# Softmax attention: the causal mask added by VectorE in the row maximum instead of by a matmul, and the second query projection placed behind the last transposes of the probabilities

## The edit

The scores no longer get the mask from a matmul of the identity with the causal block. VectorE adds a mask row block to the scores, writes the masked scores to `probs` in SBUF and takes their maximum in the same instruction, one for each head; a memset of a small tile stands ahead of each pair. ScalarE's exponential reads `probs` in place of PSUM. Projections and transposes that reuse the score areas wait for the maximum (`lk["max"]`) and no longer for the exponential. The second query projection of the next turn stands behind the transposes of unit 3, and ScalarE's copies follow that order. In the first turn of a group the split of `wo` stands behind the transposes on both engines. `sq` holds one tile instead of two.

```diff
@@ TensorE, scores
                     for k, (x, z) in enumerate(((0, 0), (0, 1), (1, 0))):
-                            if k == 2:
-                                pe.matmul(out[:, (kb - 1) * P:kb * P], ident_r[:, :], causal_r[:, :], start=False, stop=False)
                         mm = pe.matmul(out, qT[x][:, h, tt * P:tt * P + P], keysT[z][:, 0:kb, :]...,
@@ TensorE, turn
-                    pe.wait_ge(done["s"], 4 * n + 1)
+                    pe.wait_ge(lk["max"], 4 * n + 1)
...
                     pe.wait_ge(done["pT"], 4 * n + 1)
                     probs_T(2, n)
-                    if front:
-                        query(1, n + 1)
                     pe.wait_ge(done["pT"], 4 * n + 2)
                     probs_T(3, n)
+                    if front:
+                        query(1, n + 1)
                     if front:
                         pe.wait_ge(done["kv"], n + 2)
                     values(0, n, odd)
@@ ScalarE, square_q
+                    if not (isinstance(m, int) and m == 0) or tt:
+                        act.wait_ge(lk["ssq"], k - 1)
@@ ScalarE, exps
-                    if not first:
-                        act.wait_ge(full["pT"], 4 * (n - 1) + u + 1)
-                        ins = act.activation(probs[:, u, j, 0:kb * P], s_area[u][:, j * 512:j * 512 + kb * P], ACT.Exp,
+                        ins = act.activation(probs[:, u, j, 0:kb * P], probs[:, u, j, 0:kb * P], ACT.Exp,
@@ ScalarE, turn
+                    probsT_hi(0, n)
+                    probsT_hi(1, n)
                     if pos == "start":
                         weights_hi("wo", g + 1)
-                    probsT_hi(0, n)
-                    probsT_hi(1, n)
...
                     probsT_hi(2, n)
+                    probsT_hi(3, n)
                     if front:
                         square_q(n + 1, 0)
                         copy_q(n + 1, 1)
-                    probsT_hi(3, n)
@@ VectorE, row_max
-                def row_max(u, n):
+                def row_max(u, n, first):
                     kb = keys_of(u // 2)
+                    if not first:
+                        dve.wait_ge(full["pT"], 4 * (n - 1) + u + 1)
                     dve.wait_ge(full["s"], 4 * n + u + 1)
-                    dve.tensor_reduce(s_max[:, u, :], s_area[u][:, :].rearrange("p (j c) -> p j c", j=2)[:, :, 0:kb * P], AX.X, ALU.max)\
-                       .then_inc(lk["max"], 1)
+                    dve.memset(carrier[:, :], 0.0)
+                    for j in range(2):
+                        ins = dve.tensor_tensor_reduce(out=probs[:, u, j, 0:kb * P], in0=s_area[u][:, j * 512:j * 512 + kb * P],
+                                                       in1=mask[:, (KB - kb) * P:KB * P], scale=1.0, scalar=-3.0e38,
+                                                       op0=ALU.add, op1=ALU.max, accum_out=s_max[:, u, j:j + 1])
+                    ins.then_inc(lk["max"], 1)
@@ VectorE, turn
-                    if pos == "start":
-                        weight_lo("wo", 4 * g + 4)
                     probsT_lo(0, n)
...
                     probsT_lo(3, n)
+                    if pos == "start":
+                        weight_lo("wo", 4 * g + 4)
```

More of the change, by code:

```diff
@@ L1151, in softmax_attention_phase @@
     xnT, ctxT = t.pair("xnT", [P, KC, S]), t.pair("ctxT", [P, KC, S])
-    sq, q_raw = t.sb("sq", [P, TB, HG * HD1]), t.sb("q_raw", [P, TB, HG * HD1])
+    sq, q_raw = t.sb("sq", [P, HG * HD1]), t.sb("q_raw", [P, TB, HG * HD1])
     probs = t.sb("probs", [P, 4, 2, KB * P])
@@ L1160, in softmax_attention_phase @@
     half, q_eps, k_eps = consts[:, 0:HG], consts[:, HG:2 * HG], consts[:, 2 * HG:2 * HG + 2]
-    ident, causal = t.sb("ident", [P, P]), t.sb("causal", [P, P])
-    ident_r, causal_r = t.sb("ident_r", [P, P], F32R), t.sb("causal_r", [P, P], F32R)
+    ident = t.sb("ident", [P, P])
+    mask = t.sb("mask", [P, KB * P])
+    carrier = t.sb("carrier", [P, 2])
     sq_k = t.sb("sq_k", [P, TB, HD1])
@@ L1193, in softmax_attention_phase @@
     loaded = t.sems("loaded", "const xn ctx res wq wkv wo")
-    init_done, tables, rope_w = t.sem("init_done"), t.sem("tables"), t.sem("rope_w")
+    init_done, rope_w = t.sem("init_done"), t.sem("rope_w")
     lk = t.sems("lk", "ssq sseq scq qb sqk ssk ssek rk ka krot max bias pinv p")
@@ L1254, in _ @@
                 load_wq(0)
-                for name, dst_c in (("ident", ident), ("causal", causal), ("cos", cos), ("sin", sin)):
+                for name, dst_c in (("ident", ident), ("causal", mask[:, (KB - 1) * P:KB * P]), ("cos", cos), ("sin", sin)):
                     sp.dma_start(dst_c[...], d[name]).then_inc(loaded["const"], 16)
@@ L1373, in _ @@
                 pe.wait_ge(loaded["const"], 16 * 10)
-                pe.wait_ge(tables, 2)
                 keys_T(0)
@@ L1401, in turn @@
                         keys_values(kv_ps[1], ctxT, wkv_ctx, "kv_ctx")
-                    pe.wait_ge(done["s"], 4 * n + 2)
+                    pe.wait_ge(lk["max"], 4 * n + 2)
                     probs_T(0, n)
-                    pe.wait_ge(done["s"], 4 * n + 3)
+                    pe.wait_ge(lk["max"], 4 * n + 3)
                     probs_T(1, n)
-                    pe.wait_ge(done["s"], 4 * n + 4)
+                    pe.wait_ge(lk["max"], 4 * n + 4)
                     if front:
@@ L1412, in turn @@
                     probs_T(2, n)
+                    pe.wait_ge(done["pT"], 4 * n + 2)
+                    probs_T(3, n)
                     if front:
                         query(1, n + 1)
-                    pe.wait_ge(done["pT"], 4 * n + 2)
-                    probs_T(3, n)
                     if front:
@@ L1472, in square_q @@
                         act.wait_ge(lk["sseq"], k - 2)
+                    if not (isinstance(m, int) and m == 0) or tt:
+                        act.wait_ge(lk["ssq"], k - 1)
                     for h in range(HG):
                         cols = slice(h * HD1, h * HD1 + HD1)
-                        ins = act.activation(sq[:, tt, cols], q_raw[:, tt, cols], ACT.Square, scale=float(HD1) ** -0.5,
+                        ins = act.activation(sq[:, cols], q_raw[:, tt, cols], ACT.Square, scale=float(HD1) ** -0.5,
                                              accum_out=q_ss[:, tt, h:h + 1])
@@ L1524, in _ @@
                 act.wait_ge(loaded["const"], 16 * 10)
-                act.copy(ident_r[:, :], ident[:, :]).then_inc(tables, 1)
-                act.copy(causal_r[:, :], causal[:, :]).then_inc(tables, 1)
                 kv_part("kv", 0, 0, 0)
@@ L1590, in _ @@
                 constants, first_tiles, tiles = ffn.gpsimd(pool)
+                pool.memset(mask[:, 0:(KB - 1) * P], 0.0)
                 pool.memset(half, -0.5)
@@ L1788, in _ @@
                 weight_lo("wo", 4)
+                dve.wait_ge(init_done, 1)
+                dve.wait_ge(loaded["const"], 16 * 10)
                 def turn(g, b, n, pos, odd):
                     first, front, prep = pos == "first", pos != "last", pos not in ("pen", "last")
-                    row_max(0, n)
-                    row_max(1, n)
+                    row_max(0, n, first)
+                    row_max(1, n, first)
                     invert(0, n)
                     normalise(0, n)
-                    row_max(2, n)
+                    row_max(2, n, first)
                     invert(1, n)
                     normalise(1, n)
-                    row_max(3, n)
+                    row_max(3, n, first)
                     if pos == "last":
```

## What the kernel has to compute

```python
q = (x @ wq).reshape(B, L, 16, 128)              # 16 heads, 4 key/value groups
k, v = x @ wk, x @ wv                            # own keys and values, causal
k_ctx, v_ctx = ctx @ wk_ctx, ctx @ wv_ctx        # context keys and values, unmasked
q, k, k_ctx = rms_norm(q), rms_norm(k), rms_norm(k_ctx); q, k = rope(q), rope(k)
causal = where(j > i, -inf, 0)
mask = concatenate([zeros((L, T)), causal], axis=1)   # T = L = 256
probs = softmax(einsum(q, concat[k_ctx, k]) / sqrt(128) + mask)
out = einsum(probs, concat[v_ctx, v]) @ wo
```

## Where the time went without the edit

| | |
|---|---|
| median of three runs | 1848.4 us |
| the profiled execution: its own time, its span | 1853.74 us, 1851.6 us |
| busy, share of the span | PE 92%, DVE 67%, ACT 56%, POOL 45% |
| granted TensorE clock, mean | 0.974 |
| one turn, from score matmul to score matmul (1004.41 to 1036.83 us) | 32.42 us |
| mask matmuls (L1339) | 8 a turn, mean 221 ns busy |
| one query projection in that turn (12 matmuls on L63) | 2.83 us |
| row maximum (L1731), two heads in one reduction | 957 ns for 768 elements, 1217 ns for 1024 |
| memset of a small tile on DVE (L1014) | 59 ns |

### One profiled run, no edit

One profiled execution on the slowest core, in us unless ns is written; L12 is line 12 of the kernel. 1 busy time (PEld: TensorE's weight loads), 2 busy tenths in 40 slices (PEclk: granted clock), 3 DMA queues, 4 the chain that ended last, 5 costly groups with the idle time before them and its releaser, 6 DMA issues.

```text
span 1851.6 us, 30042 instructions
## 1 busy us (share of the span) xinstructions
PE 1708.3 (92%) x10212; PEld 1385.4 (75%) x10244; DVE 1232.0 (67%) x2293; ACT 1038.5 (56%) x2096; POOL 834.2 (45%) x869
## 2 busy tenths in 40 slices
PE   7999999599958999999999999999999999888887
PEld 6999898355537888878888888888888888744443
DVE  4334664399946676766757657666776666679995
ACT  5645454266646565665655646556565565556664
POOL 1111120154526445364453644635546354257886
PEclk9999999699988999999999999999999999999999
DMA  8744576422334212214122123121213211232121
GB/s 302 287 181 169 233 269 253 149 88 94 103 134 149 83 56 68 68 46 148 58 69 68 46 81 126 58 79 45 80 59 135 70 46 67 79 122 67 52 68 40
DMA packets 94067, 203.49 MB, mean 110 GB/s; under 512 B 8336, under 2 KB 42128, under 8 KB 89616
## 3 DMA queue, kind: packets, MB, share of 16 engines
q1 hardware_dynamic: 93968, 202.22, 31.0%
HBM read 157.23 MB, written 44.96 MB: 109 GB/s over the span
## 4 chain that ended last, share of the span: by engine, by line
PE 48%; DVE 11%; POOL 6%; issue 3%; ACT 2%; DVEq 0%; POOLq 0%; ACTq 0%
PE c_A L63 13%; PE c_D L63 8%; PE c_C L63 5%; PE c_B L63 4%; POOL d_h L989 3%; PE c_C L1340 2%; PE c_D L1340 2%; PE c_B L1349 2%; PE c_C L1349 2%; DVE c_probsT_lo L1696 2%; PE c_A L1340 2%; PE c_B L1340 2%; ACT c_probsT_hi L1513 2%; PE d_ps L849 1%; DVE d_up L1058 1%
## 5 line engine op out<-in xcount | busy, mean ns | idle before, releaser
L1630 POOL TENSOR_TENSOR c_k_sse<-c_k_ss,c_consts 128x2 f32<-128x2 f32 x64 | 12.5, 195 | 475.2 <-DVE c_k_ss L1703 475.0
L1504 ACT ACTIVATE c_probs<-c_A,c_n_bias,c_q_scale 128x384 f32<-128x384 f32 x64 | 42.4, 667 | 153.7 <-DVE c_n_bias L1736 153.7
L1696 DVE TENSOR_TENSOR c_probsT_lo<-c_C,c_probsT_hi 128x768 fp32r<-128x768 f32 x64 | 69.5, 1086 | 74.8 <-ACT c_probsT_hi L1513 74.8
L1747 DVE TENSOR_SCALAR c_probs<-c_probs,c_p_inv 128x384 f32<-128x384 f32 (+1 forms) x256 | 104.7, 451 | 4.5
L63 PE MATMUL c_D<-c_wq_hi,c_xnT_hi 128*128 128x512 f32 x256 | 105.3, 411 | 0.0
L63 PE MATMUL c_A<-c_probsT_hi,c_v_hi 128*128 128x512 f32 x224 | 93.0, 415 | 12.5 <-DVE c_probsT_lo L1696 12.5
L63 PE MATMUL c_D<-c_wq_hi,c_xnT_lo 128*128 128x512 f32 x256 | 100.7, 393 | 0.0
L63 PE MATMUL c_D<-c_wq_lo,c_xnT_hi 128*128 128x512 f32 x256 | 100.1, 391 | 0.0
L1696 DVE TENSOR_TENSOR c_probsT_lo<-c_B,c_probsT_hi 128x768 fp32r<-128x768 f32 x64 | 69.6, 1088 | 37.1 <-ACT c_probsT_hi L1513 37.1
L1618 POOL TENSOR_TENSOR c_q_rows<-c_q_a,c_q_b 128x512 f32<-128x512 f32 x64 | 87.3, 1364 | 6.9 <-POOL c_q_b L1614 3.8
L1696 DVE TENSOR_TENSOR c_oT_lo<-c_A,c_oT_hi 128x512 fp32r<-128x512 f32 x64 | 43.9, 689 | 69.7 <-ACT c_oT_hi L1518 69.7
(11 more groups left out here) (311 smaller groups left out, 6039.5 us busy)
## 6 DMA issues: line engine op xcount, KB each, us to landing
a_ffn_raw<-in_ffn_w SPq DMA_DIRECT2D x8, 3072.0 KB, 17.3
a_ffn_raw<-in_ffn_w SPq DMA_DIRECT2D x8, 2496.0 KB, 10.4
c_raw_xn<-xnT SPq DMA_DIRECT2D x64, 256.0 KB, 3.4
c_raw_ctx<-in_ctxT SPq DMA_DIRECT2D x32, 512.0 KB, 4.9
c_x_res<-xw SPq DMA_DIRECT2D x32, 512.0 KB, 3.7
xw<-c_y SPq DMA_DIRECT2D x32, 512.0 KB, 2.8
ffn_ternary<-a_ffn_out SPq DMA_DIRECT2D x4, 1536.0 KB, 15.2
ffn_ternary<-a_ffn_out SPq DMA_DIRECT2D x4, 1248.0 KB, 8.3
```

What stands on the lines that cost most here:

```text
L1696: dve.tensor_tensor(dst_pair[1], ps_ap, f32(dst_pair[0]), ALU.subtract).then_inc(out_sem, 1)
L1747: ins = dve.tensor_scalar(row, row, p_inv[:, u, j:j + 1], None, ALU.mult)
```

## Forecast, written ahead of the run

TensorE was taken to bound the attention: 1.28 us a turn gained (0.88 plus 0.4), about 0.5 us given back, leaving 0.8 us a turn, 25 us; some 8 us taken off gave 1831 us, between 1814 and 1862.

## Timing with the edit

The edit saved 1.3% of the run time.

The changed kernel takes 1825.08 us (median of 4 runs, 1823.05 to 1829.27) against 1847.87 us before in the same comparison: the ratio is 0.9873, with a 95% interval of 0.9855 to 0.9891, so about 23 us less. The profiled execution took 1824.84 us, with a span of 1823.1 us.

The account below looks back on a forecast made before the run.

Parts of the forecast that it names:

- an unpriced instruction: VectorE's fused add and maximum, without a row in the profile, may cost more than a plain operation; some 8 us taken off.
- Removed matmuls: TensorE's row of scores: eight mask matmuls a turn go, each worth 0.11 us, 0.88 us a turn.
- The closed wait of the value products: TensorE's wait for unit 3's low part, 0.4 us a turn, goes as the moved projection runs while unit 3 is split.
- The new stall before unit 3's transposes: TensorE arrives at 1019.9, unit 1's low part is out at 1020.4: a wait of about 0.5 us a turn.
- VectorE's extra time: Two plain-priced operations and a memset cost 0.15 us more than the one reduction, 0.6 us a turn, absorbed by the key-squares wait.
- The rival: Each of eight fused instructions takes 0.2 us more than a plain one; 0.8 us a turn lost, 1874 us; slower: 0.21.
- One to one: Before unit 3's transposes, every delay of VectorE reaches TensorE in full.
- the sum: Over 32 turns: 1.28 us a turn gained, about 0.5 us waited, leaving 0.8 us a turn, 25 us.

## Afterwards

### Why the prediction was right

The main cause is the mask's eight matmuls a turn on TensorE, an engine that ran almost without a gap: with them left out, and nothing else changed, the inner turn fell from 32.42 to 31.53 us. (The attention is 32 turns, one for each batch and group of heads, eight turns a group; a turn's softmax is cut into four units, 0 to 3.) With only the mask moved to VectorE the inner turn fell to 31.68 us and the whole kernel to 1826.12 us (ratio 0.9871), where the full change brought 31.56 us and 1825.08 us (ratio 0.9873). The forecast was 1831 us, with 25 us saved less 8 us for an unpriced instruction. Its mechanism held; the terms that had the wrong size are named below.

- **Removed matmuls, forecast 0.11 us each and 0.88 us a turn.** Measured 0.90 us on the scores alone (5.78 to 4.88 us). The distance between starts was the right price. By their busy time, 221 ns, the eight would have been worth 1.77 us, twice the truth.
- **The closed wait of the value products, forecast 0.4 us.** The value products took 5.54 us before and take 4.89 us now, 0.65 us less. The term was mis-sized: 0.40 us is what the waits view calls idle, but over the wait two steps from matmul to matmul took 1.09 us instead of 0.46, so it cost 0.63 us.
- **The new stall before unit 3's transposes, forecast 0.5 us.** The second query projection no longer stands in front of them, so TensorE waits there until VectorE has split off the low part of unit 1, which frees the PSUM area that they write. In alternate turns it is 0.47 and 0.59 us, and in the longer ones unit 2's transposes come another 0.1 us late; these two kinds of turn are 31.46 and 31.67 us long. It is the same sort of gap, moved: alone, with the mask still on TensorE, the moved projection saved 0.47 us a turn (1835.35 us, ratio 0.9915), and on top of the moved mask only 0.12 us. The two parts save 0.74 and 0.47 us alone and 0.86 us together, because the first brings TensorE 0.9 us earlier to a place where only VectorE's progress counts: with the projection moved alone the stall was 0.24 us, with both it is 0.47 or 0.59.
- **VectorE's extra time, forecast 0.15 us a unit, with 8 us of the total kept back in case the fused add and maximum cost more.** It does not: 0.69 us for 512 elements, beside 0.68 for a plain two-input operation of that shape. The read of the accumulator (83 ns) and the memset (60 ns) run mostly beside it. A unit takes 0.08 to 0.13 us more than the old reduction, 0.38 us a turn instead of the forecast 0.6. The 8 us were a reserve that was not needed: without it the forecast would have been 1823 us, 2 us from the measured time. The rival, 0.2 us more for each of the eight, fell with the same rows.
- **One to one.** The forecast said that every delay of VectorE ahead of unit 3's transposes reaches TensorE in full. When 0.52 us of VectorE's work (the context key rows) was put behind the low part of unit 1, the turn shortened by 0.48 us and the kernel took 1813.35 us (ratio to before 0.9796). So about 12 us of the change's worth lay unused in the order of VectorE's list.
- **What the sum left out.** It counted 0.8 us in all 32 turns. In the three first turns of a group, where a new `wo` is split, next to nothing was won: 34.44, 35.43 and 34.31 us became 34.44, 34.85 and 34.43. The wait of 1.7 to 2.5 us for VectorE there is gone, but for 0.7 us in one of them, and one of 2.2 to 2.6 us for GpSimd's query rows has come. With the mask moved and the split of `wo` left in its old place those turns took 35.55, 37.01 and 35.43 us, but at a granted clock of 0.95, and the lower clock makes up about 1.6 us of each; whether the later split saves time at the full clock is open.
- **Single turns that are longer.** In every profiled execution single turns at the borders between groups are 1.5 to 3.7 us longer than their sisters, when two engines meet in another order or the clock falls with a wait. The one before the change had 5.8 us of this in the turns before the last of a group, the one after about 2 us, so the two spans differ by 28.5 us and the medians by 23. The sum had no term for it: that the measured gain of 23 us is so near to its 25 is in part luck.

### What to carry to other kernels

Price a matmul in a dense row by the distance between starts, with the one behind it included, and a gap by the same distance; busy and idle figures miss it in either direction (221 ns for a worth of 110, 0.40 us for a loss of 0.63). When the bounding engine gets shorter, ask which waits on other engines were covered by what went away: two savings that each hold alone can lead into the same wait (0.74 and 0.47 us here, 0.86 together). When a stall is left, look in the list of the engine that is waited for: work that nobody needs yet, ahead of what is awaited, can be moved behind it at no cost (here for 0.48 us a turn). And when a stretch is longer in one run than in another, look at its granted clock before giving the cause to the edit.

### What the runs showed of the hardware

- The fused instruction reads scores in PSUM and the mask in SBUF, writes SBUF and keeps the maximum at the rate of a plain two-input operation: 553 to 556 ns for 384 elements, 685 to 687 ns for 512. The second starts 0.61 us behind the first, with the accumulator read between them.
- ScalarE's exponential takes slightly longer from SBUF than from PSUM: 698 against 667 to 670 ns for 384 elements, 810 against 774 to 792 ns for 512.
- In a first turn of a group the split of `wo` now meets GpSimd's rotation of the queries. VectorE's and GpSimd's timelines of the changed kernel:

```profile
850.57 2.83 DVE L1678 TENSOR_TENSOR c_wo_lo<-c_raw_wo,c_wo_hi 128x2048 fp32r<-128x2048 f32 x1
```

```profile
850.52 0.72 POOL L1609 TENSOR_TENSOR c_q_b<-c_q_raw,c_q_sin 128x256 f32<-128x256 f32 x1
851.21 2.78 POOL L1610 TENSOR_TENSOR c_q_b<-c_q_raw,c_q_sin 128x256 f32<-128x256 f32 x1
854.15 1.55 POOL L1614 TENSOR_TENSOR c_q_rows<-c_q_a,c_q_b 128x512 f32<-128x512 f32 x1 [0.16 <-POOL c_q_b L1610]
```

The second half of the rotation took 2.78 us, where its like took 0.75 us in an inner turn, and VectorE's own instruction 2.83 us against 2.29 before; both have two inputs in SBUF. The Trainium skill, SBUF — State Buffer, section "Who interferes with whom", says that a VectorE instruction with two SBUF inputs contends with a GpSimd instruction that reads SBUF, and these rows agree. TensorE then waits 2.6 us for GpSimd's query rows. Two delays add up to that: these 2 us, and 1.8 us by which GpSimd's work of that turn starts later than in an inner turn, as it waits for a conversion on ScalarE that stands behind ScalarE's own split of `wo` (1.92 us); some 0.9 us of slack take up a part. Whether another place for the split would free that time was not tried.

- The same kind of meeting made the long turns of the kernel before. VectorE's split of `wq` and GpSimd's query rows start within 0.02 us of each other there, and one is held until the other is through. In two turns GpSimd's took 3.40 and 3.42 us (1.29 is its usual time) beside VectorE's 2.29, and TensorE waited 2.4 us; in the third GpSimd's took 1.28 us and VectorE's 3.42, and TensorE waited 0.23 us. The first of the two and the third, in the kernel before:

```profile
801.06 2.29 DVE L1682 TENSOR_TENSOR c_wq_lo<-c_raw_wq,c_wq_hi 128x2048 fp32r<-128x2048 f32 x1 [0.21 <-ACT c_wq_hi L1445]
801.08 3.40 POOL L1618 TENSOR_TENSOR c_q_rows<-c_q_a,c_q_b 128x512 f32<-128x512 f32 x1
...
1333.75 1.28 POOL L1618 TENSOR_TENSOR c_q_rows<-c_q_a,c_q_b 128x512 f32<-128x512 f32 x1
1333.76 3.42 DVE L1682 TENSOR_TENSOR c_wq_lo<-c_raw_wq,c_wq_hi 128x2048 fp32r<-128x2048 f32 x1 [0.23 <-ACT c_wq_hi L1445]
```

  With the change GpSimd's starts 0.12 us before VectorE's in all three, and VectorE's takes 3.3 us.
- The granted clock fell to the lower level behind some waits of TensorE: with the mask alone moved, behind those of 2.13, 3.50 and 2.03 us. It did not behind others: with the context key rows moved two turns have the same wait of 3.01 us, one with a fall and one without, and the changed kernel kept 1.00 over waits of 2.56, 2.15 and 2.64 us. The fall behind the wait of 2.13 us cost 1.6 us: nine steps of 512-column matmuls took 3.64 us instead of 2.07.
